# All high products of a chunk ahead of its low products in a graph network on one core

### Which function is being tuned?

```python
h = jnp.maximum(_layernorm(x, axis=-1), 0.0)
x = x + layer(h)          # four layers: SAGE (two convolutions), gated (GRU), GCN, plain sum

# the sum over edges, in each layer
agg = jax.ops.segment_sum(h[src], dst, num_segments=N)

# in the gated layer, for 3 steps, with a weight for each edge type
t = jnp.einsum('nd,kod->kno', h, W_et) + b_et[:, None, :]
a = jax.ops.segment_sum(t[etypes, src], dst, num_segments=N)
h = gru(a, h)
```

### Which lines change?

In a chunk TensorE takes the high products of the blocks 0 to 23 first, and then the low products of the blocks 0 to 23 with block 24 last. It waits for each of six quads of high parts by the semaphore of the high parts, and for each of seven quads of low parts by the one of before. In the first typed step the transposes of a quad (`follow`) come behind that quad's high products. On VectorE, the low parts of all quads are made after the values of all quads.

```diff
-            def accumulate(bank, slot, sem, ready={}, follow=None):
+            def accumulate(bank, slot, sem, ready=(), follow=None):
                 with pe.If(fast > 0):
-                    for b in range(NB):
-                        if b in ready:
-                            pe.wait_ge(S(ready[b][0]), ready[b][1])
-                        for r in range(2 if b < HB else 1):
-                            t = mm(ps[:, bank, 0:CH].rearrange("p (g d) -> p g d", d=GD), op[:, b, r, :], ring8[:, slot, b],
+                    for r in range(2):
+                        for b in range(HB + r):
+                            if ready and b % 4 == 0:
+                                pe.wait_ge(S(ready[r][0]), ready[r][1] + b // 4 + 1)
+                            t = mm(ps[:, bank, 0:CH].rearrange("p (g d) -> p g d", d=GD), op[:, b, r if b < HB else 0, :], ring8[:, slot, b],
                                    start=(b == 0 and r == 0), stop=(b == HB), skip_group_check=follow is not None)
-                        if follow is not None and b < HB and b % 4 == 3:
-                            follow(b // 4)
+                            if follow is not None and r == 0 and b % 4 == 3:
+                                follow(b // 4)
+                        if follow is not None and r == 0:
+                            follow(NQ - 1)
                     t.then_inc(S(sem), 1)
-                    if follow is not None:
-                        follow(NQ - 1)
...
-            def in_quads(sem, n):
-                return {4 * q: (sem, n + q + 1) for q in range(NQ)}
+            def parts(high, n_high, low, n_low):
+                return (high, n_high), (low, n_low)
...
-            untyped("l0b", in_quads("q_op", 0))
+            untyped("l0b", parts("q_high", 0, "q_op", 0))
...
-                ready = {4 * q: ("tr_copied", (step + 1) * NQ + q + 1) for q in range(NQ)} if step else in_quads("ln_op", LN["l1"])
+                ready = parts("high", (step - 1) * NQ, "tr_copied", (step + 1) * NQ) if step else parts("ln_high", LN["l1"], "ln_op", LN["l1"])
...
-            untyped("l2a", in_quads("ln_op", LN["l2"]))
+            untyped("l2a", parts("ln_high", LN["l2"], "ln_op", LN["l2"]))
...
-            untyped("l2b", in_quads("q_op", NQ))
+            untyped("l2b", parts("q_high", NQ, "q_op", NQ))
...
-            untyped("l3a", in_quads("ln_op", LN["l3"]))
+            untyped("l3a", parts("ln_high", LN["l3"], "ln_op", LN["l3"]))
...
# VectorE, layernorm()
                     normalise(b0, b1).then_inc(S("ln_ln"), 1)
-                    if q > 0:
-                        low(q - 1)
-                low(NQ - 1)
+                for q in range(NQ):
+                    low(q)
...
# VectorE, product()
                     dve.wait_ge(S("value"), use * NQ + q + 1)
-                    if q > 0:
-                        low(q - 1)
-                low(NQ - 1)
+                for q in range(NQ):
+                    low(q)
```

More of the change, by code:

```diff
@@ L728, in _, with dense @@
             for step in range(NSTEP):
-                ready = {4 * q: ("tr_copied", (step + 1) * NQ + q + 1) for q in range(NQ)} if step else in_quads("ln_op", LN["l1"])
+                ready = parts("high", (step - 1) * NQ, "tr_copied", (step + 1) * NQ) if step else parts("ln_high", LN["l1"], "ln_op", LN["l1"])
                 general(f"l1s{step}", 2, KT)
-                def dense(k, c, ready={}, follow=None):
+                def dense(k, c, ready=(), follow=None):
                     gate(S(f"ty_piece{k}"), c * 16 + 16)
```

### What did one profiled run look like?

The page is one execution under the profiler, slowest core; times in us unless marked ns, Lnnn a source line. Parts: engine busy times, 40 slices in busy tenths (PEclk is TensorE's granted clock), DMA queues, the critical chain, the costliest instruction groups (busy, mean ns, idle before and its releaser), DMA issues.

```text
span 1730.7 us, 25264 instructions
## 1 busy us (share of the span) xinstructions
PE 1581.9 (91%) x9203; PEld 945.5 (55%) x9203; DVE 605.8 (35%) x1272; ACT 361.0 (21%) x537; POOL 32.9 (2%) x40
## 2 busy tenths in 40 slices
PE   1369999989899999999999999999999999799897
PEld 0258888885555555554555555455555557455444
DVE  3899999974592000001000000200000004315332
ACT  0366666650021111111000000100000001101000
POOL 2400000000010000000000000000000000000000
PEclk9679999999999999999999999999999999899999
DMA  6335555544423333332333333233333320133332
GB/s 159 87 86 144 147 149 152 144 138 154 190 101 133 123 119 125 130 133 101 133 133 133 133 133 133 101 133 123 120 125 130 133 100 1 67 127 139 133 107 96
DMA packets 131984, 213.86 MB, mean 124 GB/s; under 512 B 59139, under 2 KB 115194, under 8 KB 117582
## 3 DMA queue, kind: packets, MB, share of 16 engines
q1 hardware_dynamic: 124848, 203.93, 34.6%
q0 software_dynamic: 1568, 5.82, 1.2%
q10 hardware_dynamic: 5502, 3.19, 0.8%
HBM read 170.77 MB, written 42.14 MB: 123 GB/s over the span
## 4 chain that ended last, share of the span: by engine, by line
PE 79%; DVE 10%; issue 7%; ACTq 2%; DVEq 1%; ACT 0%; DMA 0%
PE ps L631 60%; PE ps L741 4%; PE ps L526 3%; DVE ring L1225 1%; PE ps L498 1%; DVE ring L1235 1%; ACTq L814 1%; DVE hr L1076 1%; PE ps L751 1%; PE ps L747 1%; PE ps L750 1%; PE ps L746 1%; PE ps L749 1%; PE ps L745 1%; DVE bst L1053 1%
## 5 line engine op out<-in xcount | busy, mean ns | idle before, releaser
L631 PE MATMUL ps<-ring,op 128*128 128x448 fp8e4 x5488 | 1051.4, 354 | 16.5 <-DVE op L1085 14.6
L631 PEld LDWEIGHTS ps<-ring,op 128*128 128x128 f16 x5488 | 538.8, 98 | 527.2 <-issue 19.9
L1470 DVE TENSOR_TENSOR tmp<-ps,T 128x448 f32<-128x448 f32 x21 | 13.1, 625 | 743.9 <-PE ps L741 743.9
L526 PE MATMUL ps<-ring 128*128 128x104 f16 x1568 | 164.3, 273 | 27.0 <-DVE ring L1235 23.5
L526 PEld LDWEIGHTS ps<-ring 128*128 128x128 f16 x1568 | 142.4, 114 | 45.1 <-DVE ring L1235 36.7
L983 ACT ACTIVATE tmp<-ps 128x448 f32<-128x448 f32 x84 | 45.5, 541 | 538.7 <-PE ps L631 538.7
L1227 DVE TENSOR_TENSOR ring<-iota,tmp 128x2048 f16<-128x2048 f16 x98 | 119.4, 1219 | 8.8 <-PE ps L526 8.8
L1235 DVE TENSOR_TENSOR ring<-ring,T 128x1664 f16<-128x1664 f16 x98 | 100.5, 1025 | 13.6 <-DVE ring L1230 1.9
L917 ACT ACTIVATE ring<-ps 128x832 uint16<-128x832 f32 x98 | 79.6, 864 | 37.8 <-PE ps L526 36.8
L917 ACT ACTIVATE hr<-ps 128x832 uint16<-128x832 f32 x98 | 79.7, 864 | 36.7 <-PE ps L526 36.3
L987 ACT ACTIVATE tmp<-ps,brz 128x448 f32<-128x448 f32 x21 | 13.3, 634 | 271.5 <-PE ps L749 271.5
(11 more groups left out here) (242 smaller groups left out, 1002.0 us busy)
## 6 DMA issues: line engine op xcount, KB each, us to landing
ring<-adjacency SPq DMA_DIRECT2D x112, 1400.0 KB, 6.0
adjacency<-ring SPq DMA_DIRECT2D x49, 384.0 KB, 2.7
adjacency<-hr SPq DMA_DIRECT2D x49, 384.0 KB, 2.7
adjacency<-ring SPq DMA_DIRECT2D x98, 8.0 KB, 2.3
adjacency<-hr SPq DMA_DIRECT2D x98, 8.0 KB, 2.3
out<-x_nm SPq DMA_DIRECT2D x1, 1536.0 KB
T<-in_dst SPq DMA_DIRECT2D x1, 390.6 KB
T<-in_src SPq DMA_DIRECT2D x1, 390.6 KB
```

Source lines behind the costliest of these rows:

```text
L526: t = mm(ps[:, q * 2 + w % QW // 4, at:at + OC].rearrange("p (k c two) -> p k c two", k=KM, two=2), ohp[:, s, w, :], oho[:, s, w, :, :, :] ...
L631: t = mm(ps[:, bank, 0:CH].rearrange("p (g d) -> p g d", d=GD), op[:, b, r, :], ring8[:, slot, b], start=(b == 0 and r == 0), stop=(b == H ...
```

### What were the times without the change?

| | before |
|---|---|
| median of 3 runs | 1735.75 us (1735.03 to 1735.85) |
| profiled execution | 1732.56 us, span 1730.7 us |
| TensorE matmul busy | 1581.9 us (91%) |
| of it L631, the products with the adjacency | 1051.4 us, 5488 matmuls |
| VectorE busy | 605.8 us (35%) |
| ScalarE busy | 361.0 us (21%) |
| TensorE waiting at L631 for a low part (L1085) | 14.6 us, 4 times, longest 6.8 |
| TensorE waiting at L426, the transposes, for normalised features (L1076) | 6.4 us, once |

### What happened to the run time?

Run time stayed within half a per cent, down by 0.35%.

| | before | after |
|---|---|---|
| median of 7 runs each | 1735.2 us (1734.75 to 1737.08) | 1729.44 us (1727.79 to 1731.22) |
| ratio, 95% interval | | 0.9965 (0.9954 to 0.9977) |
| profiled execution, its span | 1732.56 us, 1730.7 us | 1728.81 us, 1726.3 us |
| TensorE waiting at L631 for parts of features | 14.6 us (low parts, L1085) | 11.5 us (high parts, L862) |

The change makes the kernel 5.8 us faster (1735.2 - 1729.44), with an interval of 4.0 to 8.0 us.

What follows compares the result with a forecast made beforehand. The prediction took TensorE to bound the kernel once a pass runs, with gains only in the first chunk of each pass. Its terms, 1.0 + 1.5 + 2.0 = 4.5 us saved, gave 1731.3 us, range 1728.5 to 1734.6.

Steps and rivals of the forecast that it cites:

- The products of the last pass and of the first typed pass start about 1.0 us sooner: Start of the last and first typed passes: products no longer wait for the first low part, about 1.0 us each.
- Layer 2's first pass gains about 2 us: Layer 2's first pass: without six low parts between, normalisation ends some 3 us earlier; 2 us counted.
- The first typed step gains another 0.5 us: First typed pass: transposes and ScalarE copies follow each other sooner, perhaps 0.5 us beyond the earlier start.
- The two passes that follow a projection gain nothing: The two product passes: they start when TensorE has finished projecting, so nothing is gained.
- The later typed steps gain nothing: Typed steps after the first: they start behind transposes that need low parts anyway, so nothing is gained.
- The low parts end when they did before: Low parts end then or sooner, about 0.6 us a quad against 0.75 us for its products; TensorE should not run dry.
- Added waits that are already met cost nothing: Running chunks, evictions 9.27 us apart: TensorE bounds the kernel there, so the added waits are priced at nothing.
- The way to the other side: First chunks: high quads every 1.1 us leave gaps holding TensorE's clock at half in two passes, 5.4 us, ending at 1736.7 us; doubted.

### Why the prediction of 1731.3 us was right, and which term was too small

The main cause: in three of the seven passes low parts stood between the features and TensorE's first products. In the first typed pass and in the last pass TensorE waited for the first low part, although the high part was ready about 1.0 us earlier; in layer 2's first pass its transposes waited for values that stood behind low parts in VectorE's queue. With the high products first and the low parts last it starts 0.96, 0.96 and 2.24 us sooner (first typed step, last pass, layer 2). These are 4.16 us; about 1.6 us more come from a gap behind the first typed chunk that closed. At equal clock, that is with the time that TensorE lost at half clock taken off, the three stretches are 5.9 and 6.0 us shorter in two traces of the changed kernel, against 5.8 us between the medians.

The prediction took 4.5 us off a median of 1735.75 us. The gain was 5.8 us, off a median of 1735.2 us in the seven runs, so that the measured 1729.44 us lies in the lower part of its range.

- *The products of the last pass and of the first typed pass start about 1.0 us sooner, with the first high part.* Right: 1.84 us after the first normalisation instead of 2.80, and the same in two traces of the changed kernel.
- *Layer 2's first pass gains about 2 us, because the transposes follow an unbroken normalisation.* Right: 9.77 us to the first product instead of 12.01, with the last value ready 3.0 us sooner, as forecast. With the low parts put back between the values in that layer alone it was 12.01 us again.
- *The first typed step gains another 0.5 us as transposes and copies follow each other sooner.* This is the term that was too small, and most of what came instead has another cause. The step gained 2.3 to 3.0 us up to its second eviction (2.7 to 2.8 us at equal clock), where 1.0 and 0.5 us were forecast. Before, the last block was transposed at the end of the chunk, and TensorE stood idle for 1.65 us ahead of the second chunk, where the program waits for ScalarE's copy of these transposes. The change also moved these transposes ahead of the 25 low products, and the gap vanished. With these transposes alone put back at the chunk's end, 1.46 us of idle time came back, and at equal clock the second eviction came 1.6 us later. The faster flow that the prediction named is left with some 0.2 us (2.74 - 0.96 - 1.6, an estimate). The row with the gap was in the trace before; it had not been counted.
- *The two passes that follow a projection gain nothing.* Right: 0.00 to 0.03 us in both. But they are where half of the change would have hurt: with TensorE's order alone the first of them lost 1.1 us (2.04, less 0.95 for a projection that ran slower), with VectorE's order alone they lost 4.6 and 1.9 us.
- *The later typed steps gain nothing.* Right as to their start, 6.82 us after the transposes in step 2 before and after. What differs behind it is the moment at which the clock rises (-0.5 and -0.9 us in step 2, nothing at equal clock) and a pause of 1.3 to 1.6 us in step 3. It came in three of seven traces of these kernels and variants, with TensorE's old program as with the new, but only with VectorE's new order; whether it belongs to that order is open.
- *The low parts end when they did before, so that TensorE does not run dry on them.* Right: in the last pass the last one ends 11.08 us after the first normalisation begins, before and after, and TensorE does not stop for one.
- *Added waits that are already met cost nothing.* Right: chunks stay 9.26 to 9.28 us apart with thirteen waits instead of seven.
- *The way to the other side: high products at full clock outrun the quads, and gaps hold the clock at half.* That high products outrun the quads is real, but not in the changed kernel, where a quad is normalised every 1.03 us and TensorE starts at half clock with 1.49 us for four products. It came when TensorE's order was changed alone and the low parts stayed between the values: quads then came every 1.63 us, TensorE ran dry three times in the last pass, and that stretch grew by 1.56 us over before. That gaps held the clock at half was not seen; the products after those gaps ran at the full-clock pace, four in 0.93 us.

Both halves of the change are needed. TensorE's order alone took 1734.98 us, a ratio to before of 0.9998 (0.9988 to 1.0007), because most of what it gained in the first typed step (2.97 us) it lost in layer 0 (1.1 us) and in the last pass (1.56 us); VectorE's order alone took 1749.64 us, a ratio of 1.0078.

What stays open: the starts repeat within 0.01 us and the three stretches within 0.1 us at equal clock, but what one execution shows moves by up to 1.2 us a pass with the clock, so that layer 3's 0.96 us at the start were 0.68 us at the second eviction in one trace and 0.08 us in another. There is one trace of the kernel before, and the interval of the gain is 4.0 to 8.0 us: that 5.9 or 6.0 meets 5.8 so closely is partly luck. Not shown are why TensorE pauses in typed step 3, which costs 2.3 to 2.6 us where it comes, and what fills the 1.1 us of the closed gap that pass between the end of the copy and the next product.

### What carries over to other kernels?

When a consumer takes two parts of the same data and only one is ready early, let it take all the early parts first, but then reorder the producer as well: either half alone gained nothing here or cost 14 us. Compare such a change pass by pass, between instructions that every trace has, and take off what the clock did; and look at the end of the first chunk as well as at its start: work that is moved ahead of a long run of products also hides the wait for its result.

### What did the runs show of the hardware?

TensorE's clock rises at a different moment from one execution to the next. Here are two stretches of the last pass that begin with the first product, in the changed kernel's first trace and in its second (columns: stretch, its length, busy time and instructions of PE, PEld, DVE, ACT and POOL, granted clock, DMA share, GB/s):

```profile
1641.30:1645.60 4.30, 4.29 (x13) 1.76 (x14) 4.23 (x18) 2.28 (x4) 0.00 (x0) 0.52 0.00 0
```

```profile
1639.80:1645.20 5.40, 5.34 (x15) 2.23 (x16) 5.33 (x22) 2.94 (x6) 0.00 (x0) 0.50 0.00 0
```

TensorE had been idle for 5.6 and 5.8 us ahead of them. In the first the clock was up 4.2 us after the first product (0.52 over 4.3 us), in the second it was still at 0.50, the lower level of 1.2 GHz, after 5.4 us. A product at that level takes 0.37 us instead of 0.189 us, so each further microsecond at half clock costs half a microsecond. The Trainium skill, page "TensorE: Matmul & The Clock Gate", section "Part 1: The HAM clock gate", says that the same kernel runs a different number of slow matmuls at its start from one execution to the next; these traces agree, here behind an idle stretch, with 4.2 against more than 5.4 us.

TensorE paused for 1.3 to 1.6 us behind the first few products of typed step 3 in three of seven traces (of the changed kernel once in two, and of two of its variants), with nothing that it waited for in the profile. In the 6 to 7 us around it the profile's DMA queue for instructions moves 0.03 MB in the traces with the pause and 0.02 to 0.03 MB in those without, so loading of instructions is a candidate and no more than that. The Trainium skill, page "Runtime: NRT & Kernel Launch", section "Instruction fetch mechanics", says that engines fetch their instructions in blocks ahead of use, mostly hidden, and that a taken branch out of what is loaded stalls; no run here shows whether that is what happened.
